# Forward transform: the column products of a pair move between the second and third quarter of the next pair's row products

**Profiler page.** The page is one execution under the profiler, slowest core; times in us unless marked ns, Lnnn a source line. Parts: engine busy times, 40 slices in busy tenths (PEclk is TensorE's granted clock), DMA queues, the critical chain, the costliest instruction groups (busy, mean ns, idle before and its releaser), DMA issues.

```text
span 8244.6 us, 327023 instructions
## 1 busy us (share of the span) xinstructions
PE 6615.5 (80%) x142381; PEld 4190.8 (51%) x142381; DVE 4840.9 (59%) x6940; ACT 4338.0 (53%) x4449; POOL 492.7 (6%) x271
## 2 busy tenths in 40 slices
PE   7789977769888867778888777688888899986666
PEld 3777753338666533367566433385665333324444
DVE  1137778871677778833777788616777222225555
ACT  4136654431577744412777544316776788863333
POOL 0320000004000000022000000140000000000000
PEclk8899988889999988889999888899999999998888
DMA  5967778779899978788999878798999333330000
GB/s 202 313 241 274 273 256 270 271 247 328 320 378 382 383 254 268 267 280 294 388 381 377 318 267 270 250 319 340 378 381 377 133 142 142 142 107 4 4 4 4
DMA packets 476221, 2109.15 MB, mean 256 GB/s; under 512 B 63776, under 2 KB 261280, under 8 KB 379040
## 3 DMA queue, kind: packets, MB, share of 16 engines
q1 hardware_dynamic: 476064, 2106.71, 70.3%
HBM read 1295.00 MB, written 809.50 MB: 255 GB/s over the span
## 4 chain that ended last, share of the span: by engine, by line
issue 66%; PE 18%; POOL 5%; DMA 4%; ACT 4%; DVE 2%; ACTq 0%; SPq 0%; POOLq 0%; DVEq 0%
PE ps L837 5%; DMA arena<-field 4%; POOL arena L664 3%; POOL arena L663 2%; PE ps L761 2%; PE ps L846 2%; ACT arena L1250 2%; ACT arena L1333 1%; PE ps L768 1%; DVE arena L1688 1%; PE ps L853 1%; PE ps L785 1%; ACT arena L1312 0%; PE ps L737 0%; PE ps L1100 0%
## 5 line engine op out<-in xcount | busy, mean ns | idle before, releaser
L1250 ACT ACTIVATE arena<-arena,norm 128x1024 f32<-128x1024 f32 x1024 | 1225.5, 1234 | 466.6 <-DMA arena<-field 465.3
L1257 ACT ACTIVATE arena<-arena,norm 128x1024 f32<-128x1024 f32 x784 | 908.8, 1230 | 948.1 <-DMA arena<-field 932.0
L1312 ACT ACTIVATE arena<-ps,small 128x1024 f32<-128x1024 f32 x1024 | 1082.1, 1107 | 570.8 <-PE ps L768 517.6
L1628 DVE BATCH_NORM_STATS2 stats_ax<-arena 128x512 f32 (+1 forms) x2048 | 1262.2, 679 | 196.5 <-ACT arena L1312 196.3
L737 PE MATMUL ps<-arena 128*128 128x128 f32 x4096 | 904.6, 389 | 179.3 <-DMA arena<-spectra 90.1
L768 PEld LDWEIGHTS ps<-cst,arena 32*64 32x64 f32 x65536 | 796.8, 133 | 447.9 <-issue 392.3
L688 PE MATMUL ps<-arena,cst 64*32 64x512 f32 x6272 | 589.3, 875 | 539.5 <-DVE arena L1595 539.5
L761 PE MATMUL ps<-arena,pw 64*64 64x512 f32 x6144 | 814.6, 634 | 255.0 <-ACT arena L1312 245.8
L737 PEld LDWEIGHTS ps<-arena 128*128 128x128 f32 x4096 | 898.0, 312 | 190.1 <-issue 189.9
L1581 DVE STREAM_TRANSPOSE arena<-arena 128x1024 f32<-128x1024 f32 x784 | 914.0, 1225 | 22.7 <-ACT arena L1257 22.7
L768 PE MATMUL ps<-cst,arena 32*64 32x64 f32 x65536 | 846.0, 235 | 44.5 <-issue 44.5
(11 more groups left out here) (321 smaller groups left out, 5856.2 us busy)
## 6 DMA issues: line engine op xcount, KB each, us to landing
arena<-field SPq DMA_DIRECT2D x448, 2048.0 KB, 9.0
field<-arena SPq DMA_DIRECT2D x256, 2048.0 KB, 12.5
arena<-spectra SPq DMA_DIRECT2D x32, 4096.0 KB, 16.7
products<-arena SPq DMA_DIRECT2D x128, 1024.0 KB, 6.2
arena<-products SPq DMA_DIRECT2D x256, 512.0 KB, 12.6
spectra<-arena SPq DMA_DIRECT2D x192, 512.0 KB, 3.9
spectra<-arena SPq DMA_DIRECT2D x16, 2048.0 KB, 7.1
arena<-in_wr SPq DMA_DIRECT2D x64, 512.0 KB, 7.2
```

The costliest lines, as they stand in the source:

```text
L1250: act.activation(v, v, func, bias=norm[:, 1:2], scale=norm[:, 0:1]).then_inc(s_h.sem, 1)
L1257: act.activation(a_x[buf][:, cols], a_y[buf][:, cols], func, bias=norm[:, 1:2], scale=norm[:, 0:1]).then_inc(a_h.sem, 1)
L1312: act.activation(c_o[1 - buf][:, o:o + 2 * BANK], ps[:, bank:bank + 2, :].rearrange("p a b -> p (a b)"), ACT.Identity, bias=layer_bias).th ...
L1628: dve.bn_stats(stats[:, (p - 1) * 8 + n, :], c_o[1 - buf][:, n * BANK:(n + 1) * BANK]).then_inc(c_bn.sem, 1)
```

**Old kernel.**

- time, median of 3: 8247.71 us (8246.43 to 8249.52)
- the profiled execution: 8246.58 us, span 8244.6 us
- granted clock of TensorE, mean: 0.905
- TensorE busy: 6615.5 us (80%)
- VectorE busy: 4840.9 us (59%)
- ScalarE busy: 4338.0 us (53%)
- DMA: 256 GB/s over the span

**Computes.**

```python
M1, M2, WIDTH, LAYERS = (16, 16, 64, 4)          # batch 128, images of 64 x 64
for l in range(LAYERS):
    xf = jnp.fft.rfft2(h)                        # the change acts here
    top = jnp.einsum('bixy,ioxy->boxy', xf[:, :, :M1, :M2], w1)
    bot = jnp.einsum('bixy,ioxy->boxy', xf[:, :, -M1:, :M2], w2)
    ...
    sc = jnp.fft.irfft2(of, s=(h.shape[-2], h.shape[-1]))
    y = sc + pw                                  # then normalized over the batch
    h = jax.nn.gelu(y, approximate=False)
```

**Modification.** TensorE's column products of the pair before are issued behind the second quarter of the present pair's row products, and ahead of the third. They are also ordered differently among themselves: the half `ch` is now the outermost loop, and each half waits for its own transpose. Every product, operand and semaphore increment stays.

```diff
-                    if prev:
-                        pe.wait_ge(*a_t2.at(it - 1, 2))
+                    def columns(ch):
+                        pe.wait_ge(*a_t2.at(it - 1, ch + 1))
                         pe.sem_inc(pe_waits, 1)
                         for r in range(2):
                             for part in range(2):
-                                for ch in range(2):
-                                    j = 2 * part + ch
-                                    for b in range(2):
+                                j = 2 * part + ch
+                                for b in range(2):
...
+                    def rows(q):
+                        if q == 0:
+                            pe.wait_ge(*a_t2.at(it - 1))
+                        pe.wait_ge(*a_t1.at(it, q + 1))
+                        pe.sem_inc(pe_waits, 1)
...
                     if cur:
-                        for q in range(4):
...
+                        rows(0)
+                        rows(1)
+                    if prev:
+                        columns(0)
+                        columns(1)
+                    if cur:
+                        rows(2)
+                        rows(3)
```

More of the change, by code:

```diff
@@ L692, in slot @@
-                    if cur:
-                        for q in range(4):
[L694 to L708, removed]
+                                j = 2 * part + ch
@@ new lines, in columns @@
+                                for b in range(2):
+                                    o = 64 * r + 32 * part
+                                    mm = pe.matmul(ps[32 * j:32 * j + 32, 4 + b, :], cs["row_fwd"][HALF[b], o:o + 32],
+                                                   a_g[HALF[b], 1024 * ch + 512 * r:1024 * ch + 512 * r + 512], start=(r == 0), stop=(r == 1))
+                                    if r == 1 and j == 3:
+                                        mm.then_inc(a_f2m[b].sem, 1)
@@ new lines, in rows @@
+                    def rows(q):
[3 more added lines that the diff above has]
+                        pe.sem_inc(pe_waits, 1)
+                        for wh in range(2):
+                            for hh in range(2):
+                                for g in range(4):
+                                    b, ch = (g // 2) ^ (hh * exchanged), g % 2
+                                    j = 2 * b + hh
+                                    o = 2048 * wh + 512 * q + 256 * hh
+                                    mm = pe.matmul(ps[32 * j:32 * j + 32, 2 * ch + q // 2, 256 * (q % 2):256 * (q % 2) + 256],
+                                                   cs["col_fwd"][32 * g:32 * g + 32, 32 * wh:32 * wh + 32],
+                                                   a_hT[32 * g:32 * g + 32, o:o + 256], start=(wh == 0), stop=(wh == 1))
+                                    if q == 3 and wh == 1 and hh == 1:
+                                        mm.then_inc(a_f1m[g].sem, 1)
```

**Effect.** Run time went up by 4.5%.

The changed kernel took 8615.06 us (median of 4 runs, 8606.12 to 8624.76) against 8247.07 us for the kernel before: ratio 1.0449, 95% interval 1.043 to 1.0467, or 368 us more. The forecast was slower, 8517 us; the time lies above the range given.

A forecast was written before the change was run, and what follows sets the result against it. VectorE and TensorE were taken to bound each other in a forward-stage loop; 1.07, 0.23 and some 0.1 us made 1.40 us a pair, times 192 pairs 269 us, giving 8517 us, range 8470 to 8595.

The forecast's parts named there:

- one more switch of product: In each forward slot, one more switch between column and row products: some 0.1 us a pair.
- the slot's first product waits for a transpose of the same slot: At the slot's head, the first quarter of row products waits for the first input transpose: 1.07 us a pair.
- a wait for the second transpose: The second quarter of row products waits for the next input transpose, 1.15 us against 0.92: another 0.23 us a pair.
- column and row products keep the lengths that the trace of before shows: In the forward loop, column products take 3.57 us and row products 3.68 us, 0.92 a quarter, with work unchanged.
- the slot of 10.00 us is typical: One forward turn of 10.00 us stands for all, as TensorE idles 2.75 us once per pair before column products.
- VectorE's idle time ahead of the transposes of the row sums only grows: VectorE's idle time ahead of its last transposes in a forward slot, 1.9 us before, only grows.
- loads and activations don't enter: Next pair's activation starts 3.9 us ahead of its first transpose; loads move later by less than the turn lengthens.
- The rival: Column products by channel half take 2.2 us, not 3.6, giving 1.4 us back: 8248 us; chances within 0.2% 0.04, faster 0.02.

**Why the time came out 98 us above the prediction.**

**The main cause: TensorE starts each slot 1.12 us later, and runs more of it at half clock.** A slot is TensorE's work for one pair of images: the column products of the pair before, and the four quarters of row products of the present pair; VectorE's transposes feed both. In the kernel before, the work at the head of TensorE's slot, the column products, was ready as soon as VectorE had turned the row sums. The change puts row products there, and their input is turned by VectorE only after those same row sums. TensorE's idle stretch grew from 2.75 to 3.87 us a pair: VectorE, which had waited 1.64 us a pair for row products and nearly never for column products, now waits 2.98 us for the column products and 0.56 us for row products (584.0 and 109.0 us over 196 pairs). With only that late start added to the old order the kernel took 8552.36 us, 305 of the 368 us; 215 of these are the wait itself (1.12 us times 192 pairs). With the column products moved as in the change, but in their old order among themselves, it took 8602.50 us, 50 more; how these divide between one more switch of product and the clock isn't shown. The new order among them accounts for the rest, 13 us, as far as two separate measurements can say.

**Forecast: slower, because the slot's first product waits for a transpose of the same slot.** Right in direction, and that wait is there: 1.12 us more idle time a pair, where 1.07 was forecast. The rest of the forecast sum was 0.23 us for a wait for the second transpose and 0.1 us for one more switch of product, 1.40 us a pair and 269 us in all. The second wait isn't there as the kernel ran: at half clock the first quarter of the row products lasts longer than a transpose, 1.80 us (half of 3.60) against 1.15. With TensorE's idle time filled by constant matmuls in both kernels, so that both ran this stage at full clock, they took 8294.21 and 8032.91 us: 261 us, 1.36 us a pair. That this comes so close to 269 is in part luck. In the filled kernel before, row products took 4.06 us in place of 3.68, since their last quarter waited for its input transpose. The filled kernel with the change had no such wait in its last half, which took 1.96 us; the head, the first two quarters up to the column products, took 2.29 us where the sum had 2.07.

**Forecast: column and row products keep the lengths that the trace of before shows, 3.57 and 3.68 us.** This is the step that failed: the sum has no term for a change in TensorE's clock. The 3.57 us had been read as the column products' cost. They were measured at a granted clock of 0.52; at full clock the same 32 matmul records take 1.95 us, as one slot in seven of the kernel before showed. With the change, row products stand where the clock is low, and half of them take 3.60 us in place of the 1.84 us assumed, while the column products get partly faster (2.95 or 1.98 us). The low clock isn't moved one for one: the time at half clock went from 2.9 to 4.9 us a slot. Filling TensorE's idle time, which brought the clock of this stage to 1.00, took 321 us off the kernel with the change (8615.06 to 8294.21 us) and 214 us off the kernel before (8247.04 to 8032.91). The 107 us between them are what the low clock cost more with the change than before it, and the forecast, whose sum lay 8 us above the 261, missed by 98 us. As VectorE's work sets the pace of the filled kernel before, the 214 us are the clock's price in that kernel, and not all that TensorE alone would gain.

**Forecast: the slot of 10.00 us is typical.** Only nearly: the idle stretch was typical at 2.75 us, but the mean slot was 9.76 us, since one slot in seven, of 8.6 to 8.7 us at full clock, lies between those of 10. Had the reason for the short slots been sought, the clock would have been found.

**Forecast: VectorE's idle time ahead of the transposes of the row sums only grows.** It shrank, from 1.64 to 0.56 us a pair, since only half of the row products now stand behind the column products; the wait moved ahead of the transposes of the outcome, 2.98 us a pair. The sum didn't use this.

**Forecast: loads and activations don't enter.** Right: the transposes of the input waited for the activation only four times, for 23.1 us in all after and 22.7 us before, which fits the starts of the four forward stages.

**The rival: column products by channel half pack into 2.2 us, giving all back.** They do take 2.05 us, but at full clock, where the old order takes 1.95. The new order is 0.1 us worse; the speed is the clock's.

What stays open is what decides how long the clock stays low: the length of the idle stretch, or how busy TensorE is around it. The runs show idle stretches of 1.6 us with the clock up, of 2.75 us with 30% of the time at half, and of 3.87 us with 40 to 42%; in the filled kernels the added matmuls change both idle time and activity, so they don't part the two.

**What to carry to other kernels.**

Before a matmul's length is carried from a trace to another place in the order, read the granted clock of that very stretch: what looks like the cost of the first group after an idle stretch can be the cost of the low clock there, and another group pays it when it comes to stand there. In a loop of two engines put at the head of a slot the work that is ready first, since a start that is later by 1.12 us cost 1.6 us here, and one that was earlier by 1.2 us gave back 1.3 us. A filler of matmuls that nothing reads is a way to price the clock: it makes two variants comparable at full clock, as long as no other engine then sets the pace.

**What the runs showed of the hardware.**

- In the forward stage of layer 1 TensorE's clock fell to half behind an idle stretch of 2.75 us in six of seven slots, and stayed up behind the same 2.77 us in the seventh. With 1.6 us it stayed at 1.00. With 3.87 us and the old order (only the late start added) it was low in every slot, and in every third of them for longer: slots of 12.20 us among those of 10.86 and 11.08.
- More work made the kernels faster: seven 128x128 by 256 matmuls a slot, of which nothing was read, took 321 us off the changed kernel and five took 214 us off the one before.
- TensorE stays with the order in which it is given matmuls: in the kernel with the change the transposes of the row sums ended at 1511.52, so the column products behind the row products had their input, and TensorE idled on to 1512.79, until it could start the row products. The Trainium skill's page "TensorE: Matmul & The Clock Gate", section "The mechanism" of its part on packing, says that matmuls start and end strictly in order; the trace agrees.
- At full clock 32 matmul records of 64x32 by 512 take 1.95 us and 128 of 32x32 by 256 take 3.7 us; with the channel half outermost the first took 2.05 us.
